# Exchanged product buffers, joined spectrum halves, earlier rows and a second layer norm on VectorE in a fused embedding, convolution and FFN kernel

## The edit

The two product halves exchange their buffers: the first is in `xv`, the second in `px`. Both halves of the forward transform are computed one after the other, ahead of the way up's groups 4 to 7. The next but one image's patches and rows, which stood at the head of the next round, are computed around group 7 of the way up, in other banks of PSUM; `h1t` lies at another place. VectorE makes the norm's statistics straight behind the first product half. The second norm is applied by VectorE (subtract the mean, multiply by the root), not by ScalarE (scale and bias), so that its bias is no longer computed.

```diff
--- before.py
+++ after.py
@@ -54,7 +54,7 @@
 
 PAIRS = ((2, (4, 5)), (1, (3, 2)), (0, (0, 1)))
 PAIR_AT = {2: 1, 1: 2, 0: 3}
-DOWN_BANK = {2: 4, 1: 5, 0: 7}
+DOWN_BANK = {2: 7, 1: 5, 0: 7}
 
 
 ROW_BANK = (0, 1, 6)
@@ -163,7 +163,6 @@
         self.mv2_done = sem("mv2_done")
         self.va2_done = sem("va2_done")
         self.rs2_done = sem("rs2_done")
-        self.nb2_done = sem("nb2_done")
         self.ln2_done = sem("ln2_done")
         self.coef_done = sem("coef_done")
         self.res_norm_done = sem("res_norm_done")
@@ -240,7 +239,7 @@
             pass
         px = sb("px", [128, 4 * NQ * D])
 
-        full_all = sb("full", [128, 3 * CH + 2 * NPATCH])
+        full_all = sb("full", [128, 4 * CH])
         st = sb("st", [T, NT, 6])
         mv1 = sb("mv1", [T, NT, 2])
         va1 = sb("va1", [T, NT])
@@ -264,15 +263,14 @@
         rowe = ids_all[V:V + FR, :].rearrange("p (b c) -> p b c", b=B)
         hb = (h_even[0:T, :].rearrange("p (t c) -> p t c", t=NT), h_odd[:, :, :])
 
-        full = full_all[:, 0:4 * CH].rearrange("p (b c t) -> p b c t", b=2, c=2)
-        h1t = full_all[:, 3 * CH:3 * CH + 2 * NPATCH].rearrange("p (k t) -> p k t", k=2)
-        nb2 = va2[:, 1, :]
+        full = full_all[:, :].rearrange("p (b c t) -> p b c t", b=2, c=2)
+        h1t = full_all[:, 0:2 * NPATCH].rearrange("p (k t) -> p k t", k=2)
         vf = vf_all[0:T, :].rearrange("p (j r q c) -> p j r q c", j=2, r=2, q=NQ)
         yt = vf_all[:, NT * D:NT * D + 2 * L].rearrange("p (h t) -> p h t", h=2)
         uc = uc_all[:, :].rearrange("p (m t) -> p m t", m=6)
         half = 2 * NQ * D
-        xf = tuple(z[0:T, 0:half].rearrange("p (r q c) -> p r q c", r=2, q=NQ) for z in (px, xv))
-        room = tuple(z[0:T, half:2 * half] for z in (px, xv))
+        xf = tuple(z[0:T, 0:half].rearrange("p (r q c) -> p r q c", r=2, q=NQ) for z in (xv, px))
+        room = tuple(z[0:T, half:2 * half] for z in (xv, px))
 
         frames_in = xv[0:NF, 0:V + 2 * KF + 1]
         iotar, dftw, wnd = frames_in[:, 0:V], frames_in[:, V:V + 2 * KF], frames_in[:, V + 2 * KF:V + 2 * KF + 1]
@@ -309,6 +307,13 @@
                 return at0[:, 1, m, :, :]
             return at1_lo[:, m - 4, 2:L + 2].rearrange("p (c t) -> p c t", c=2)
 
+
+        def patch_bank(i):
+            return 5 if i else 0
+
+        def row_bank(i, j):
+            return 2 + j if i else ROW_BANK[j]
+
         def gate_banks(g):
             return (2, 4)[g % 2]
 
@@ -413,23 +418,21 @@
             def patches_up(i):
                 pe.wait_ge(s.xp_in, 16 * i + 16)
 
-                if i == 1:
-                    pe.wait_ge(s.h_done, 3)
-                elif i:
-                    pe.wait_ge(s.f1_done, 8 * (i - 2) + 7)
+                if i:
+                    pe.wait_ge(s.vf_done, 6 * (i - 1) + 4)
                 for m in range(2):
                     for k in range(KP // 128):
-                        o = mm(bk[:, 0, m * NPATCH:(m + 1) * NPATCH], w1[:, k, m * 128:(m + 1) * 128], xp[:, k, :],
+                        o = mm(bk[:, patch_bank(i), m * NPATCH:(m + 1) * NPATCH], w1[:, k, m * 128:(m + 1) * 128], xp[:, k, :],
                                start=(k == 0), stop=(k == KP // 128 - 1))
                     o.then_inc(s.h1_ready, 1)
 
             def rows(i):
                 pe.wait_ge(s.onehot_done, 3 * i + 3)
 
-                if i >= 2:
-                    pe.wait_ge(s.f1_done, 8 * (i - 2) + 8)
+                if i:
+                    pe.wait_ge(s.vf_done, 6 * i)
                 for t in range(NT):
-                    dst = bk[0:T, ROW_BANK[t // 2], (t % 2) * D:(t % 2 + 1) * D]
+                    dst = bk[0:T, row_bank(i, t // 2), (t % 2) * D:(t % 2 + 1) * D]
                     if t == 0:
                         pe.wait_ge(s.h1_done, 2 * i + 2)
                     n = min(max(NPATCH - t * T, 0), T)
@@ -449,10 +452,6 @@
 
             def turn_front(i):
 
-                if i:
-                    pe.wait_ge(s.vf_done, 6 * i)
-                if i >= 2:
-                    pe.wait_ge(s.out_rows_done, 3 * (i - 2) + 1)
                 for j in range(3):
                     pe.wait_ge(s.ln1_done, 6 * i + 2 * j + 2)
                     turn_pair(j, 2 + j).then_inc(s.xt_ready, 1)
@@ -494,10 +493,7 @@
             def inverse(i, j):
                 if j == 0:
 
-                    if i + 1 < B:
-                        pe.wait_ge(s.h_done, 3 * (i + 1) + 3)
-                    else:
-                        pe.wait_ge(s.f1_done, 8 * i)
+                    pe.wait_ge(s.f1_done, 8 * i)
                 pe.wait_ge(s.pw_done, 28 * i + 14 * (j + 1))
                 for q in range(NQ):
                     for k in range(2):
@@ -547,8 +543,10 @@
                 if t == 4:
                     pe.wait_ge(s.fc2_split, 2)
 
-                    if c + 1 < B:
-                        pe.wait_ge(s.vf_done, 6 * (c + 1) + 4)
+                    pe.wait_ge(s.f1_done, 8 * c + 8)
+                if t == 0:
+
+                    pe.wait_ge(s.out_rows_done, 3 * c + 1)
                 for k in range(8):
                     if t == 4:
                         pe.wait_ge(s.at_lo, 8 * c + k + 1)
@@ -624,17 +622,13 @@
             spectrum_v(0, 1)
             pe.wait_ge(s.loads_mats, MATS)
 
+            patches_up(1)
+            rows(1)
             for i in range(B):
                 c, n = i - 1, i + 1
 
-                if n < B:
-                    patches_up(n)
                 if i:
-                    down(c, 4)
-                if n < B:
-                    rows(n)
-                if i:
-                    for t in (5, 3, 2, 0):
+                    for t in (4, 5, 3, 2, 0):
                         down(c, t)
                 if n < B:
                     turn_front(n)
@@ -662,9 +656,13 @@
                 up(i, 2, 4)
                 if n < B:
                     spectrum_v(n, 0)
-                up(i, 4, 8)
-                if n < B:
                     spectrum_v(n, 1)
+                up(i, 4, 7)
+                if n + 1 < B:
+                    patches_up(n + 1)
+                up(i, 7, 8)
+                if n + 1 < B:
+                    rows(n + 1)
             for t in (4, 5, 3, 2, 0, 1):
                 down(B - 1, t)
 
@@ -696,10 +694,10 @@
 
                 act.wait_ge(s.h_ready, 3 * i)
                 if i >= 2:
-                    act.wait_ge(s.at_lo, 8 * (i - 1))
+                    act.wait_ge(s.at_lo, 8 * (i - 2) + 7)
                 act.wait_ge(s.h1_ready, 2 * i + 2)
                 for m in range(2):
-                    A(h1t[:, m, 0:NPATCH], bk[:, 0, m * NPATCH:(m + 1) * NPATCH], ACT.Silu, bias=b1[:, m:m + 1]
+                    A(h1t[:, m, 0:NPATCH], bk[:, patch_bank(i), m * NPATCH:(m + 1) * NPATCH], ACT.Silu, bias=b1[:, m:m + 1]
                       ).then_inc(s.h1_done, 1)
 
             def rows(i):
@@ -711,7 +709,7 @@
                     act.wait_ge(s.res_norm_done, 6 * (i - 1))
                 for j in range(3):
                     act.wait_ge(s.h_ready, 3 * i + j + 1)
-                    A(hb[i % 2][:, 2 * j:2 * j + 2, :], bk[0:T, ROW_BANK[j], :].rearrange("p (t c) -> p t c", t=2), ACT.Copy
+                    A(hb[i % 2][:, 2 * j:2 * j + 2, :], bk[0:T, row_bank(i, j), :].rearrange("p (t c) -> p t c", t=2), ACT.Copy
                       ).then_inc(s.h_done, 1)
 
             def apply1(i):
@@ -761,15 +759,6 @@
                     act.wait_ge(s.zt_ready, 3 * c + j + 1)
                     A(zt[:, 0, :, j * BL:(j + 1) * BL], bk[:, ROW_BANK[j], 0:2 * BL].rearrange("p (k t) -> p k t", k=2),
                       ACT.Copy).then_inc(s.zt_hi, 1)
-
-            def apply2(c, lo, hi):
-                act.wait_ge(s.nb2_done, 2 * c + 1 + (lo > 0))
-
-                if c + 1 < B:
-                    act.wait_ge(s.xt_ready, 3 * (c + 1) + 3)
-                for t in range(lo, hi):
-                    A(ln[:, t, :], hb[c % 2][:, t, :], ACT.Identity, scale=rs2[:, 1, t:t + 1], bias=nb2[:, t:t + 1]
-                      ).then_inc(s.ln2_done, 1)
 
             def silu(c, lo, hi):
                 for m in range(lo, hi):
@@ -829,12 +818,11 @@
 
             act.wait_ge(s.fc1_fold, 2)
             A(fc1[:, 0], fc1_raw, ACT.Copy).then_inc(s.fc1_split, 1)
+            patches(1)
+            rows(1)
+            apply1(1)
             for i in range(B):
                 n = i + 1
-                if n < B:
-                    patches(n)
-                    rows(n)
-                    apply1(n)
                 if i == 0:
                     act.wait_ge(s.fc2_raw, 1)
                     A(fc2[:, 0].rearrange("p a n -> p (a n)"), scale, ACT.Copy).then_inc(s.fc2_split, 1)
@@ -842,10 +830,8 @@
                     xt_high(n)
                     for g in range(3):
                         last_tap(n, g)
-                apply2(i, 0, 4)
                 if n < B:
                     last_tap(n, 3)
-                apply2(i, 4, NT)
                 if n < B:
                     last_tap(n, 4)
```

(37 more changed lines are left out.)

## What the kernel has to compute

```python
def reference(x, x_txt, ...):                      # x (8, 3, 224, 224), x_txt (8, 512) int
    # tokens: 196 patches of 768 numbers, and 512 text tokens, each of D = 256
    h = silu(patches(x) @ W1 + b1) @ W2 + b2
    h = concatenate([h, concatenate([emb[x_txt], stft_feat(x_txt) @ proj_w.T + proj_b], -1)], 1)
    # attention substitute: gated long convolution over the 708 tokens
    u = layernorm(h) @ W_in + b_in
    x0, x1, v = split(short_conv(u, short_w, short_b), 3)
    v = irfft(rfft(v * x1) * conj(rfft(k))) + filter_bias
    h = h + (v * x0) @ W_out + b_out
    # FFN, with its own norm inside and the residual of what it is given
    g = layernorm(h)                               # input of the FFN: its residual too
    z = silu((layernorm(g) * gamma + beta) @ dequant(fc1) + fc1_bias) @ dequant(fc2) + fc2_bias
    return h + g + 0.5 * z
```

## Baseline

| | us |
|---|---|
| Time, median of 3 runs | 812.62 (811.25 to 813.99) |
| Profiled execution, its own time | 812.47 |
| Span of its trace | 810.4 |
| TensorE (PE) busy | 715.0 (88%) |
| VectorE (DVE) busy | 539.6 (67%) |
| ScalarE (ACT) busy | 301.1 (37%) |
| GpSimd (POOL) busy | 253.6 (31%) |
| Granted TensorE clock, mean | 0.937 of full speed |

### One profiled run, no edit

One profiled execution on the slowest core, in us unless ns is written; L12 is line 12 of the kernel. 1 busy time (PEld: TensorE's weight loads), 2 busy tenths in 40 slices (PEclk: granted clock), 3 DMA queues, 4 the chain that ended last, 5 costly groups with the idle time before them and its releaser, 6 DMA issues.

```text
span 810.4 us, 10801 instructions
## 1 busy us (share of the span) xinstructions
PE 715.0 (88%) x4400; PEld 667.1 (82%) x4400; DVE 539.6 (67%) x914; ACT 301.1 (37%) x480; POOL 253.6 (31%) x137
## 2 busy tenths in 40 slices
PE   7777863999799997999799979999799979998797
PEld 5766752989798997899798979899789979897687
DVE  7976688665948394848766594839484876658401
ACT  1314133174215712373217421571237321740270
POOL 0200121545023801363214502380136322451170
PEclk9878895999999998999999999999899999998799
DMA  9600020001000011001000100001100000000001
GB/s 231 217 8 1 1 110 30 1 1 37 15 22 2 1 37 36 1 1 38 24 13 1 37 15 22 1 1 37 36 1 1 1 25 11 1 2 21 16 1 36
DMA packets 10074, 22.16 MB, mean 27 GB/s; under 512 B 855, under 2 KB 6851, under 8 KB 9386
## 3 DMA queue, kind: packets, MB, share of 16 engines
q1 hardware_dynamic: 9660, 20.22, 8.1%
q10 hardware_dynamic: 366, 1.27, 0.5%
HBM read 15.66 MB, written 5.80 MB: 26 GB/s over the span
## 4 chain that ended last, share of the span: by engine, by line
PE 53%; DVE 36%; ACT 5%; issue 4%; POOL 1%; DMA 0%; POOLq 0%; SPq 0%; ACTq 0%; DVEq 0%
PE banks L539 15%; PE banks L505 9%; PE banks L472 8%; PE banks L408 5%; PE banks L516 5%; PE banks L557 5%; DVE px L1085 3%; PE banks L446 3%; DVE px L1083 3%; ACT uc L748 2%; DVE st L983 2%; DVE xv L1085 2%; DVE xv L1083 2%; DVE zt L1035 1%; ACT ln L727 1%
## 5 line engine op out<-in xcount | busy, mean ns | idle before, releaser
L539 PE MATMUL banks<-zt,fc 128*128 128x354 f32 x768 | 132.9, 331 | 3.5 <-DVE zt L1035 2.2
L539 PEld LDWEIGHTS banks<-zt,fc 128*128 128x128 f32 x768 | 126.4, 192 | 7.0 <-DVE zt L1035 4.4
L472 PE MATMUL banks<-xt,win 128*128 128x356 f32 x576 | 106.4, 339 | 10.6 <-DVE uc L1057 8.9
L472 PEld LDWEIGHTS banks<-xt,win 128*128 128x128 f32 x576 | 97.0, 193 | 14.6 <-DVE uc L1057 12.1
L748 ACT ACTIVATE uc<-banks,gbias,small 128x708 f32<-128x708 f32 x48 | 45.1, 940 | 143.4 <-PE banks L472 143.4
L408 PE MATMUL banks<-vt,dft 118*118 118x512 f32 (+1 forms) x432 | 81.8, 347 | 3.7 <-DVE vt L877 3.7
L1083 DVE TENSOR_TENSOR px<-vf,kf 118x1536 f32<-118x1536 f32 x8 | 22.7, 2842 | 92.0 <-PE banks L539 86.7
L446 PE MATMUL banks<-small,ln 118*128 118x118 f32 x192 | 34.9, 340 | 55.0 <-ACT ln L727 51.3
L557 PE MATMUL banks<-fc,at 128*118 128x256 f32 x576 | 82.5, 295 | 0.0
L1054 DVE SCALAR_TENSOR_TENSOR uc<-banks,small,uc 128x708 f32<-128x708 f32 x48 | 45.7, 953 | 54.1 <-ACT uc L748 54.1
L408 PEld LDWEIGHTS banks<-vt,dft 118*118 118x118 f32 x432 | 68.4, 185 | 16.0 <-DVE vt L877 3.8
(11 more groups left out here) (157 smaller groups left out, 1294.3 us busy)
## 6 DMA issues: line engine op xcount, KB each, us to landing
out<-res SPq DMA_DIRECT2D x21, 236.0 KB
xp<-in_x SPq DMA_DIRECT2D x8, 588.0 KB, 4.4
setup<-in_fc_q SPq DMA_DIRECT2D x2, 1024.0 KB, 6.3
setup<-in_fc_scales SPq DMA_DIRECT2D x2, 1024.0 KB, 8.6
proj<-in_proj SPq DMA_DIRECT2D x2, 635.2 KB, 14.3
ids<-in_ids SPq DMA_DIRECT2D x8, 128.0 KB, 4.2
w<-in_w SPq DMA_DIRECT2D x1, 768.0 KB, 10.5
vf<-in_win SPq DMA_DIRECT2D x1, 768.0 KB, 16.7
```

What stands on the lines that cost most here:

```text
L472: o = mm(bk[:, gate_banks(g) + c, 0:CH + 2], win[:, wp, k, m * 128:(m + 1) * 128], xt[:, xq, k, c * CH:c * CH + CH + 2], start=(k == 0 and ...
L539: o = mm(bk[:, up_banks(m), 0:CH][:, ch, :], fc1[:, wp, k, m * 128:(m + 1) * 128], zt[:, xq, k, ch * CH:(ch + 1) * CH], start=(k == 0 and ...
```

## Expected

TensorE was taken to set the pace, with one wait per image on VectorE's norm chain. 5.9 us net in six images (35) plus 3.5 in the last, about nothing in the first: 812.6 - 38.5 = 774 us, range 766 to 785.

## Measured

The kernel now needs 4.4% less time.

The changed kernel takes 777.1 us (median of 4 runs, 775.85 to 777.71) against 812.9 us before. The ratio is 0.9559, with a 95% interval of 0.9539 to 0.9580: 36 us faster. The span of its trace is 775.1 us, the mean granted clock of TensorE 0.954.

The account below looks back on a forecast made before the run.

Parts of the forecast that it names:

- loses 4.9 us per image waiting for the first norm: TensorE, once per image, waits 4.9 us for the first transpose of the first layer norm, at the end of a VectorE chain.
- VectorE would need 25.5 us: From product 0's start to ln on VectorE: 25.5 us, against about 28.9 us of TensorE work, so the wait goes wholly.
- The terms given for 25.5: VectorE's way to ln: 29.0, less 5 for product steps moved, less 1.8 for addition and wait, plus 3 beside POOL.
- the earlier product start: Product 0 starts behind both spectrum groups, 4.36 us, instead of one and 8.01 us of the way up: about 3.6 us earlier.
- the earlier norm: On VectorE the norm comes right behind product 0 instead of behind half of product 1; about 5 us of steps move behind.
- Saved per image 6.9 us: Per image: 4.9 us wait, 1.5 from transposes at 1.4 instead of 2.9 us, 0.5 from the clock, 0.87 behind the wait.
- Given back per image 1.0 us: Per image: 0.5 us for the second norm, 2 us more on VectorE before awaited taps, and 0.5 for rows and low parts.
- The last image gains 3.5 us: The last image, bound by the products, gains 3.5 us.
- The first image changes by about nothing: The first image gains about nothing.
- The rival: POOL's slowed low parts delay patches, rows, norm; second norm delays taps; 7 us per image returns: about 816 us; slower 0.02.

## Looking back

### Why the prediction was right: the time, its cause and two terms that it missed

The forecast was 774 us with a range of 766 to 785, and 777.1 us was measured, against 812.9 before. The main cause is the place of the first norm's statistics and shift in VectorE's own order: with that edit alone the kernel took 772.1 us.

- **TensorE is the pace and loses 4.9 us per image waiting for the first norm.** Right. After the change that wait is absent from the pattern, and the pattern is 81.3 us instead of 87.8.
- **VectorE would need 25.5 us from the start of product half 0 to `ln`, TensorE 28.9 us to the transposes, so the wait goes wholly.** Right in both sizes: 25.0 and 29.3 us in the trace after. (The terms given for 25.5 add up to 25.2.)
- **What moved the norm forward.** The prediction credited the earlier product start and the earlier norm together. The runs separate them. With the norm's statistics and shift moved forward on VectorE, an edit of a few lines, the kernel took 772.1 us against 812.9; with all the rest of the change but without it, 816.4 us. With the earlier start alone (exchanged buffers, joined halves) it took 808.8 us, and the wait for `ln` was still 4.1 us. The earlier start was not needed for the wait to go. In the kernel before, `norm1` stood behind four steps of the second product half and `shift1` behind nine. With `norm1` directly behind the first half and `shift1` behind two steps of the second, and nothing else changed, `ln` starts 3.4 us ahead of TensorE's transposes. What pays for it is slack at the product's end: the steps of the second half end 6.4 us before TensorE reads that half (466.0 and 472.38 us), so they can come later.
- **Saved per image 6.9 us: 4.9 of wait, 1.5 of transposes, 0.5 of clock.** Wait and transposes were right in size (the transposes went from 2.93 to 1.37 us). The prediction gave ScalarE's pace as the reason for the 2.93 us. It does pace them, as TensorE's weight loads wait up to 0.30 us for `ln`, but the granted clock was 0.50 in the same stretch, and at half speed twelve transposes would take about 2.7 us by themselves (twice 1.37, an estimate). Both went with the wait. The clock was worth more than forecast: of the busy time of PE, 81.7 us on average before and 79.2 us after, 1.6 us are the transposes, and about 0.9 us is left, not 0.5. The prediction read the clock in a pattern where it came back early: in the 7 us behind the transposes it was 0.96 there and 0.77 in the pattern two images later. After the change it is 1.00 over the whole pattern, where it was 0.96 to 0.98.
- **Given back per image 1.0 us: 0.5 for the second norm on VectorE, 0.5 for rows and low parts.** The first was right, 0.6 us: the gates' wait for the taps grew from 1.1 to 1.7 us, and with the second norm back on ScalarE it was 1.0 us. The second was 0.3 us, the wait of the rows for the patches' activation. Net, six images gained 39.0 us where the forecast had 35.
- **The last image gains 3.5 us.** 4.2 us were measured from image 6 to 7, 3.4 us with the exchange and join alone, and 2.7 and 1.8 us in the changed kernel with the second norm back on ScalarE and with the norm's old place. These are single traces, so what is more than 3.5 us in the 4.2 is not shown to be the change's.
- **The first image changes by about nothing.** Wrong; this term of the sum was put at nothing, and it was a loss of 5.5 us. Before the first way down there is no group of the way up that product half 0 must wait for, so waiting for both spectrum halves is pure loss there. Product half 0 started at 107.38 us instead of 103.54, and the first way up came at 174.4 instead of 169.0 us. With the exchange and join alone it came at 172.7. A second loss is the norm's new place. TensorE passes its transposes earlier, and then waits 5.0 us for `xt`, which VectorE makes only behind the whole second product half, a wait that was not there before. The 24 gate matmuls behind that wait take 6.67 us at a mean granted clock of 0.58, instead of 4.27 us at 1.00. With the norm order alone in the kernel before, this wait is 5.2 us, the matmuls take 6.55 us, and the first way up comes 1.2 us later. The second norm on VectorE adds 0.6 us, as in every image.
- **The end was not considered at all.** From the last way up to the end the kernel after takes 45.0 us against 42.6. Its way down began 22.9 us after the last way up began (730.06 to 752.97) and not 19.5 us (767.76 to 787.29), because tile pair 2 now uses a bank of the way up and must wait for all eight activations: TensorE stops for 3.0 us in one piece, where it stopped twice for 1.0 us inside the way down. That is 1.0 us of the 2.4. Most of the rest is the clock behind that stop: the 12 matmuls there took 2.88 us at a granted clock of 0.50, against 1.57. It did not come every time: in the changed kernel with the norm's old place, which has the same banks and the same stop of 3.0 us, they took 1.66 us at 1.00, and the end took 42.4 us. With the old banks the end takes 42.6 and 42.7 us.
- **The rival, GpSimd's low parts hold up the patches, rows and norm and everything comes back.** It did not happen on this scale. The slowing was real: product half 0 of the kernel after takes 18.7 us from its start to the norm (436.16 to 454.90) instead of 15.6 (454.19 to 469.74), 3.2 us more where 3 had been allowed. But the slack of about 4 us covered it, and TensorE saw 0.3 us.

The misses, 5.5 us at the beginning and 2.4 us at the end, against 4.0 us more from six images and 0.7 from the last, make 777 of 774. That the total lies only 3 us off is in part luck: 7.9 us of losses that the forecast did not have stand against 4.7 us of gains that it did not have.

Not tried: the early rows by themselves, since in the kernel before their banks are in use at that time. The new PSUM bank of tile pair 2 was not tried alone either. That exchange, join and rows bring nothing per image once the norm stands in front is shown by two kernels with the same second norm: 80.7 us per image with them (in the changed kernel, second norm on ScalarE) and 80.7 us without them.

### What to carry to other kernels

When the pacing engine waits for the end of a chain on another engine, look first at what stands between the chain's links in that engine's own order and is needed later: here nine independent product steps stood between the end of a half and a short norm's shift, and putting seven of them (and one addition) behind the shift won 41 us in all, without a new buffer or bank. Reordering data, banks and groups to start the whole chain earlier gained 4 us alone, and nothing more on top. Judge a pipelined change in its first and last rounds too: there the condition that a reorder trades away may not bind, and the one that it puts in its place may, as in the first image here.

### What the runs showed of the hardware that was not expected

VectorE and GpSimd hinder each other strongly on operands in SBUF, and what an instruction loses goes by the length of the other engine's instruction and not by its own. These are steps of product half 0 in the kernel after, beside the low parts:

```profile
439.62 0.96 DVE L1083 TENSOR_TENSOR xv<-xv 118x768 f32<-118x768 f32 x1
439.75 7.42 POOL L1256 TENSOR_TENSOR at_lo<-full,at_hi 128x708 fp32r<-128x708 f32 x3 [4.95 <-ACT at_hi L776]
...
440.50 2.47 DVE L1085 TENSOR_TENSOR xv<-xv 118x768 f32<-118x768 f32 x1
...
443.01 2.60 DVE L1088 TENSOR_TENSOR xv<-vf,kf 118x1024 f32<-118x1024 f32 x1
...
445.53 2.20 DVE L1090 TENSOR_TENSOR xv<-vf,kf 118x512 f32<-118x512 f32 x1
...
447.65 1.21 DVE L1093 TENSOR_TENSOR xv<-xv 118x1024 f32<-118x1024 f32 x1
```

With GpSimd idle, the three slow steps take 0.95, 1.23 and 0.69 us (the first and the last row show steps that met no subtraction). Each grew by 1.4 to 1.5 us, no matter how short it was, while GpSimd's subtractions went from 1.73 to about 2.5 us each. The Trainium skill, in "SBUF — State Buffer", section "SBUF: two separate sides", says that the two engines' shared port pair is an exclusive lock and not a split of bandwidth: the one that comes second is blocked for the whole of the other's instruction when VectorE reads two inputs from SBUF and GpSimd's operation reads SBUF. The trace agrees nearly in size: one after the other, with a subtraction of 1.73 us, the three steps would take 2.7, 3.0 and 2.4 us (an estimate from the two times alone), and 2.47, 2.60 and 2.20 us were measured. The first image shows it most clearly, where a single VectorE step of 0.95 us took 5.27 us beside a GpSimd subtraction of 128 x 2048 elements that ran for 5.54 us. By these rows, where a chain on VectorE meets a row of GpSimd instructions, many short steps would pay more than few long ones; no run here tried it.
